# Ninth convolution tap of two pixel blocks in the two row halves of TensorE's array

## The chip, the cores and the metric

The kernel runs on one core of one Trainium2 chip. A core has TensorE (matrix multiply, PE in the profile; its weight loads are PEld), VectorE (DVE), ScalarE (ACT), GpSimd (POOL) and SyncE (SP, here the engine that issues transfers). Each engine works through its own list in order, and waits on semaphores that others raise. The metric is device microseconds of one whole launch, all eight images.

## The reference

The input is x, 8 images of 64 channels by 256 by 256, float32. There are two residual layers, each on a group-normalised copy of x. Layer 0 (1x1 convolution, depthwise convolutions, channel and spatial attention) is not touched. Layer 1 is where the change is:

```
hidden = einsum('bchw,oc->bohw', gn(x), w_hidden)          # 64 -> 304 channels
hdw    = depthwise 3x3 convolution of hidden, zero-padded   # 304 channels
q, k, v, v_value = split(hdw, 4)                            # 76 channels each
qf, kf, vf = rfft2 of every 8x8 patch of q, k, v            # vf scaled by fft_param
out1 = irfft2(|vf|    * e^{i(arg qf - arg kf)})
out2 = irfft2(|qf kf| * e^{i arg vf})
out3 = irfft2(|qf kf| * e^{i(arg qf - arg kf)})
cat  = [v_value * layernorm(out_j) for j in 1, 2, 3]
x    = x + einsum('bchw,oc->bohw', cat, w_proj)             # 228 -> 64 channels
```

## The kernel before, in words

Both layers loop over the images (`B` = 8). In layer 1 the 1x1 convolution and the 3x3 depthwise one are one dense convolution, 64 to 304 channels in nine taps, whose weights are the products w_hidden times tap. Pixels are the stationary operand (128 pixels, a block of two 8x8 patches, by the input channels) and weights the moving one (304 columns). A block's result has 128 partitions (pixels) and 304 columns, in one PSUM bank.

The contraction holds 64 channels for each of the 128 partitions' two halves, so a full matmul does two taps at once. `ynorm` holds the normalised rows: plane a = 0 has the image row above in partitions 0 to 63 and the row itself in 64 to 127, plane a = 1 the row below in both halves, the second shifted by one pixel. Three matmuls with `WA` (line 604) do six taps, one with `WB[:, 0]` (L605) two more, and one over 64 partitions with `WB[0:64, 1]` (L606) the ninth. In the trace each of these float32 matmuls is two passes, two weight loads and two MATMUL records.

Work goes in steps. A step (`layer1(m, s, g)` of each engine) takes one superblock of four blocks through the convolution, 128 steps to an image (`NSB`), 1024 in all, and does later stages for superblocks of one to five steps before. Only the order on each engine and the semaphores fix what runs when:

- TensorE: inverse DFT of superblock m-3 (`idft`, L586 and L587, banks 5 to 7); `conv` of m, blocks 0 to 3 in banks 0 and 1 by turns, each block waiting until the block two before was evicted (`hdw_done`); transposes of m-4 (`transpose_cat`, L627, banks 2 to 4); six DFT matmuls of m (`dft`, L614, banks 2 to 4, twice round), which wait for all four blocks to be evicted, and each for its bank (`ft_done`); projection of m-4 (`project`, L636, bank 2, the two halves of the output partitions in pairs).
- ScalarE: overflow masks of m-1 (L776, L779); eviction of block 0 (`evacuate`, L765, into `hdw`); a copy for m-3 (L786); block 1; three squares of m-3 (L795); block 2; the squares of the spectrum of m-1 (L800, L802); block 3; three transposed pieces (L810); the logarithm of the norms of m-1 (L813); six DFT evictions of m (L819); small functions (L825 to L834).
- GpSimd: three products for m-3 (L880); sums of the squares for m-1 (`n2`, L887); sums of logarithms (L891, L893); v times fft_param for m (L897).
- VectorE: normalising the next rows (L1244, in three of four steps), the residual add of m-5 (L1234), amplitudes of m-2, deviations of m-3, layernorm of m-4, the guards (L1149) and cross products of m-1.

`conv_done` counts finished blocks, and ScalarE evicts block q when it reaches that block's count. The functions that the change touches, and what calls them:

Of the kernel before, what the change touches and what calls it, by code (L numbers as in the profile page):

```python
# [18 lines left out]
ACT = mybir.ActivationFunctionType  # L19
# [3 lines left out]
HW = W // 2  # L23
# [6 lines left out]
E4 = 4 * E  # L30
# [3 lines left out]
BLK = 4  # L34
SBN = BLK * E
NSB = (H // P) * (W // (16 * BLK))
PROWS = H // P
SBROW = NSB // PROWS
LBODY = 8
# [9 lines left out]
def build(nc, B, io, out):  # L49
    ctx = ExitStack()  # L50
    with ctx:
        def sb(name, shape):
            return ctx.enter_context(nc.sbuf_tensor(name, shape, F32))

        def sem(name):
            return ctx.enter_context(nc.semaphore(name))
# [38 lines left out]
        WA = sb("WA", [128, 3, E4])  # L95
        WB = sb("WB", [128, 2, E4])
# [32 lines left out]
        def carve(parts, n):  # L129
            a = arena[0:parts, used[0]:used[0] + n]  # L130
            used[0] += n
            return a
# [5 lines left out]
        ynorm = carve(128, 2 * 2 * (W + 2) * P).rearrange("p (k a w r) -> p k a w r", k=2, a=2, r=P)  # L138
        ostage = carve(128, 2 * P * HW).rearrange("p (k r w) -> p k r w", k=2, w=HW)
        hdw = carve(128, 4 * BLK * E4).rearrange("p (k b n) -> p k b n", k=4, b=BLK)  # L140
# [29 lines left out]
        wdb = carve(128, 9 * E4).rearrange("p (t n) -> p t n", t=9)  # L170
        whT = carve(128, E4)
# [5 lines left out]
        psum = ctx.enter_context(nc.psum_tensor("psum", [128, 8, 512], F32))  # L177
# [50 lines left out]
        conv_done = sem("conv_done")  # L228
        hdw_done = sem("hdw_evacuated")
        dft_done = sem("dft_done")  # L230
        ft_done = sem("dft_evacuated")
# [62 lines left out]
        N_CHUNKS = RP // 8  # L294
        USES = 9 * NSB
        G_V, G_A, G_M = 26, 5, 10
        rows3 = (128, 128, E4 - 256)

        def tuse(m, s, k):


            return 9 * m - 12 + k if s < NSB else 9 * NSB - 12 + 3 * (m - NSB) + k

        def use(m, s, k):

            return 6 * m + k if s < 4 else 9 * m - 9 + k
# [147 lines left out]
        def _(pe):  # L454
            mm = nc.tensor.matmul
# [4 lines left out]
            for q in range(2):  # L460
                for j in range(3):
                    last = mm(psum[64 * q:64 * q + 64, 0, 0:1], pwT[0:64, j, :], dbc[0:64, j:j + 1],
                              start=(j == 0), stop=(j == 2))
# [3 lines left out]
            for k in range(6):  # L467
                mm(psum[:, 2 + k, 0:456], ones_row[:, :], wdrow[:, 456 * k:456 * k + 456],
                   start=True, stop=True).then_inc(p_setup, 1)
# [3 lines left out]
            with pe.Fori(0, B) as b:  # L473
# [68 lines left out]
                for ho in range(2):  # L542
# [3 lines left out]
                    for n in range(14):  # L546
                        a, dy = n // 7, n % 7
                        mm(psum[:, 4, 256 * ho:256 * ho + 256], band7[:, n, 128 - BAND_LO:256 - BAND_LO],
                           maps[:, a, ho, dy:dy + H], start=(n == 0), stop=(n == 13))
                    for n in range(14):  # L550
                        a, dy = n // 7, n % 7
# [26 lines left out]
                def idft(n, t):  # L578

                    pe.wait_ge(outs_done, b * NSB + n + 1)  # L580
                    for j in range(3):
                        if t >= 1:
                            pe.wait_ge(dev_done, b * 3 * NSB + 3 * n + (j - 2))
                        o = psum[:, 5 + j, 0:SBN]
                        z = cross[:, t % 2] if j == 2 else outs[:, t % 2, 2 * j:2 * j + 2]
                        mm(o, GR[:, :], z[:, 0, :], start=True, stop=False)  # L586
                        mm(o, GI[:, :], z[:, 1, :], start=False, stop=True).then_inc(idft_done, 1)  # L587

                def conv(n, t, row):

                    k = (t // SBROW) % 2
                    if t % SBROW == 0:
                        pe.wait_ge(yp_done, b * PROWS + row + 1)
                    for q in range(BLK):
                        if 4 * t + q >= 2:
                            pe.wait_ge(hdw_done, b * 4 * NSB + 4 * n + (q - 1))
                        c0 = HW * (q // 2) + 32 * (t % SBROW) + 16 * (q % 2)
                        o = psum[:, q % 2, 0:E4]

                        def pixels(half, a, dx):  # L600
                            return ynorm[0:64 * half, k, a, c0 + dx:c0 + dx + 16, :].rearrange("p w r -> p (w r)")

                        for dx in range(3):
                            mm(o, pixels(2, 0, dx), WA[:, dx, :], start=(dx == 0), stop=False)  # L604
                        mm(o, pixels(2, 1, 0), WB[:, 0, :], start=False, stop=False)  # L605
                        mm(o, pixels(1, 1, 2), WB[0:64, 1, :], start=False, stop=True).then_inc(conv_done, 1)  # L606

                def dft(n, t):

                    pe.wait_ge(hdw_done, b * 4 * NSB + 4 * n + 4)  # L610
                    for k in range(6):
                        if 6 * t + k >= 3:
                            pe.wait_ge(ft_done, b * USES + use(n, t, k) - 2)
                        mm(psum[0:NF2, 2 + k % 3, 0:SBN], (FR, FI)[k % 2][:, :],  # L614
                           hdw[:, t % 4, :, (k // 2) * E:(k // 2) * E + E],
                           start=True, stop=True).then_inc(dft_done, 1)

                def transpose_cat(n, t, m, s):

                    pe.wait_ge(cat_done, b * NSB + n + 1)  # L620
                    pe.wait_ge(vcp_done, b * NSB + n + 1)
                    if t >= 1:
                        pe.wait_ge(res_done, b * NSB + n)
                    pe.wait_ge(ft_done, b * USES + tuse(m, s, 2) - 2)
                    for k, rows in enumerate(rows3):
                        for q in range(BLK):
                            last = nc.tensor.transpose(psum[0:rows, 2 + k, 128 * q:128 * q + 128],  # L627
                                                       cat[:, t % 2, q, 128 * k:128 * k + rows], ident)
                        last.then_inc(dft_done, 1)

                def project(n, t, m, s):

                    pe.wait_ge(ft_done, b * USES + (use(m, s, 3) if s < NSB else tuse(m, s, 2)) + 1)
                    for k, rows in enumerate(rows3):
                        for h in range(2):
                            last = mm(psum[64 * h:64 * h + 64, 2, 0:256], WP[0:rows, k, :],  # L636
                                      catT[0:rows, k, 256 * h:256 * h + 256], start=(k == 0), stop=(k == 2))
                    last.then_inc(proj_done, 1)

                def layer1(m, s, g):  # L640
                    if 3 <= s < NSB + 3:
                        idft(m - 3, s - 3)
                    if s < NSB:
                        conv(m, s, m // SBROW if isinstance(m, int) else g * 2 + (s % LBODY) // SBROW)
                    if s >= 4:
                        transpose_cat(m - 4, s - 4, m, s)
                    if s < NSB:
                        dft(m, s)
                    if s >= 4:
                        project(m - 4, s - 4, m, s)  # L650

                bodies(pe, layer1, NSB, 4, LBODY)


        @block.scalar
        def _(act):
            fn = nc.scalar.activation
            with act.Fori(0, B) as b:
# [101 lines left out]
                def evacuate(n, t, q):  # L760
                    act.wait_ge(conv_done, b * 4 * NSB + 4 * n + (q + 1))
                    if t >= 4 and q == 0:
                        act.wait_ge(vv_done, b * NSB + n - 3)
                        act.wait_ge(vcp_done, b * NSB + n - 3)
                    fn(hdw[:, t % 4, q, :], psum[:, q % 2, 0:E4], ACT.Copy).then_inc(hdw_done, 1)  # L765

                def layer1(m, s, g):
                    n, t, k = m - 1, s - 1, (s - 1) % 2
# [12 lines left out]
                    if s < NSB:  # L781
                        evacuate(m, s, 0)
# [5 lines left out]
                    if s < NSB:  # L788
                        evacuate(m, s, 1)
# [6 lines left out]
                    if s < NSB:  # L796
                        evacuate(m, s, 2)
# [106 lines left out]
        def _(dve):  # L904
            v = nc.vector
# [27 lines left out]
            for tap in range(9):  # L933
                at = (tap // 3 + 1) * 5 + tap % 3 + 1
# [13 lines left out]
            for q, row, other in ((0, 0, 3), (1, 4, 1)):  # L948
                v.tensor_copy(PW5[64 * q:64 * q + 64, 64 * q:64 * q + 64], pwT[64 * q:64 * q + 64, 2, :])
                half = slice(64 * q, 64 * q + 64)  # L950
# [16 lines left out]
            for q in range(2):  # L967
                v.tensor_tensor(WB[64 * q:64 * q + 64, 0, :], whT[64 * q:64 * q + 64],
                                wdb[64 * q:64 * q + 64, 6 + q, :], ALU.mult)
            v.tensor_tensor(WB[0:64, 1, :], whT[0:64], wdb[0:64, 8, :], ALU.mult)  # L970

            for matrix, factor in ((FR, -SCALE), (FI, -SCALE), (GR, SCALE ** -2), (GI, SCALE ** -2)):
                v.tensor_scalar(matrix[:, :], matrix[:, :], factor, None, ALU.mult)
# [11 lines left out]
            with dve.Fori(0, B) as b:  # L985
                dve.wait_ge(image_done, b + 1)
                at = [0]
# [29 lines left out]
                with dve.Fori(0, N_CHUNKS // 4) as i:  # L1017
                    for k in range(4):
                        dve.wait_ge(x_in_sems[k], b * 128 + i * 32 + 32)
                        for u in range(4):  # L1020
                            t = i * 16 + (4 * k + u)
# [320 lines left out]
```

## Time and profile before

Three timed runs took 31212.81, 31222.33 and 31237.30 us (median 31222.33). The profiled execution took 31272.32 us, its span (first to last instruction) is 31270.7 us, and the mean granted clock of TensorE is 0.952 of full speed.

| engine | busy us | share of the span | instructions |
|---|---|---|---|
| PE (matmul) | 27707.1 | 89% | 108858 |
| DVE | 25719.3 | 82% | 38255 |
| ACT | 16897.8 | 54% | 33368 |
| POOL | 12122.9 | 39% | 8196 |

The shares are means over both layers. An image takes some 3900 us, of which layer 1 has about 2800: the first convolution matmul of layer 1 is at 1146 us, the last at 31198 us. In tables of instructions a row gives the line of the kernel, the engine and the operation, what is written from what, the shape and how many there were; matmul ends are modelled, so the starts of matmuls are the firmer numbers.

### The profile page before, as it was taken

What the parts mean: (1) busy time and instruction counts of PE and PEld (TensorE: products, weight loads), DVE (VectorE), ACT (ScalarE), POOL (GpSimd) and SP (SyncE); (2) the same over time, 40 slices, a digit from 0 to 9 for tenths busy, and PEclk for the clock granted to TensorE, in tenths of its full rate; (3) what the DMA queues carried; (4) which work ended last, traced back from release to release, by engine and by line L of the source; (5) the groups of instructions that cost most, each with busy time, mean ns of one, the idle gap of its engine ahead of it and who ended that gap; (6) DMA issues with size and microseconds to landing.
All of it is one profiled execution on the core that took longest, in us unless ns stands there. A gap on an engine that the chain in (4) does not pass through costs nothing.

```text
span 31270.7 us, 398411 instructions
## 1 busy us (share of the span) xinstructions
PE 27707.1 (89%) x108858; PEld 16166.8 (52%) x108858; DVE 25719.3 (82%) x38255; ACT 16897.8 (54%) x33368; POOL 12122.9 (39%) x8196
## 2 busy tenths in 40 slices
PE   7799987999879998799987999879998799987999
PEld 3455534555345554455544555445554455544555
DVE  7688876888778887788877888778887788877888
ACT  4455554555555555555554555545555555554555
POOL 1344413444134441344414444144441444414444
PEclk9899988999889998899988999989999899998999
DMA  1211112111121111211112111121111211112111
GB/s 25 67 37 37 34 23 67 36 37 34 25 69 37 35 32 24 69 37 37 31 24 69 37 37 31 24 69 37 37 31 23 70 36 37 33 22 70 37 37 31
DMA packets 1035091, 1236.21 MB, mean 40 GB/s; under 512 B 47658, under 2 KB 966806, under 8 KB 966934
## 3 DMA queue, kind: packets, MB, share of 16 engines
q1 hardware_dynamic: 1033623, 1222.66, 16.8%
q14 instruction: 1282, 10.50, 0.1%
q8 instruction: 186, 3.05, 0.0%
HBM read 951.54 MB, written 270.86 MB: 39 GB/s over the span
## 4 chain that ended last, share of the span: by engine, by line
issue 45%; PE 27%; POOL 18%; ACT 4%; DMA 3%; SPq 1%; DVE 1%; ACTq 1%; POOLq 1%; DVEq 0%
PE psum L604 9%; POOL arena L880 5%; POOL arena L887 5%; PE psum L606 4%; POOL arena L897 3%; PE psum L605 3%; PE psum L614 3%; PE psum L586 2%; DMA x_scratch<-arena 2%; POOL arena L893 2%; PE psum L636 2%; PE psum L587 2%; ACT arena L813 2%; POOL arena L891 2%; POOL arena L848 2%
## 5 line engine op out<-in xcount | busy, mean ns | idle before, releaser
L880 POOL TENSOR_TENSOR arena<-arena 128x304 f32<-128x304 f32 x3072 | 4271.3, 1415 | 9865.8 <-ACT arena L795 9865.8
L604 PE MATMUL psum<-WA,arena 128*128 128x304 f32 x24576 | 7294.8, 433 | 194.6 <-DVE arena L1244 194.6
L765 ACT ACTIVATE arena<-psum 128x304 f32<-128x304 f32 x4096 | 1737.6, 424 | 8637.7 <-PE psum L606 8637.7
L604 PEld LDWEIGHTS psum<-WA,arena 128*128 128x128 f32 x24576 | 4421.3, 190 | 2683.7 <-issue 1469.2
L1058 DVE SCALAR_TENSOR_TENSOR arena<-arena,tap_w 128x512 f32<-128x512 f32 x4096 | 3094.7, 756 | 145.4
L606 PE MATMUL psum<-WB,arena 64*128 64x304 f32 x8192 | 3180.3, 468 | 0.0
L605 PE MATMUL psum<-WB,arena 128*128 128x304 f32 x8192 | 2767.6, 419 | 0.0
L614 PE MATMUL psum<-arena,FI 128*80 128x304 f32 x6144 | 2138.3, 430 | 609.1 <-ACT arena L819 609.1
L848 POOL TENSOR_TENSOR arena<-arena 128x512 f32<-128x512 f32 x512 | 652.5, 1274 | 5122.7 <-ACT arena L703 5122.7
L819 ACT ACTIVATE arena<-psum 80x304 f32<-80x304 f32 x6144 | 2342.0, 415 | 407.9 <-PE psum L614 218.2
L1149 DVE SCALAR_TENSOR_TENSOR arena<-arena 80x1216 f32<-80x1216 f32 (+1 forms) x2048 | 2480.0, 1251 | 41.4 <-ACT arena L776 41.4
L887 POOL TENSOR_TENSOR arena<-arena 80x912 f32<-80x912 f32 x1024 | 2413.6, 2357 | 173.5 <-ACT arena L802 173.3
L1244 DVE TENSOR_SCALAR arena<-arena,cols 64x2048 f32<-64x2048 f32 (+1 forms) x768 | 1728.0, 2252 | 877.2 <-DMA arena<-x_scratch 868.9
L586 PE MATMUL psum<-arena,GR 80*128 80x304 f32 x6144 | 2209.0, 441 | 26.8 <-issue 26.8
L897 POOL TENSOR_TENSOR arena<-arena,param 80x608 f32<-80x608 f32 x1024 | 1831.6, 1789 | 931.1 <-ACT arena L819 930.6
L614 PE MATMUL psum<-arena,FR 128*80 128x304 f32 x6144 | 2115.5, 426 | 18.3 <-ACT arena L765 18.3
L587 PE MATMUL psum<-arena,GI 80*128 80x304 f32 x6144 | 2102.5, 424 | 0.0
L683 ACT ACTIVATE arena<-psum,cols 64x512 f32<-64x512 f32 (+1 forms) x3312 | 2078.3, 650 | 32.2
L606 PEld LDWEIGHTS psum<-WB,arena 64*128 64x128 f32 x8192 | 1206.7, 185 | 1688.5 <-issue 1688.5
L1159 DVE TENSOR_TENSOR arena<-arena 80x1216 f32<-80x1216 f32 x1024 | 2075.2, 2027 | 0.0
L479 PE MATMUL psum<-cols,consts 128*128 128x1 f32 x128 | 37.5, 362 | 2142.1 <-DVE cols L998 2084.8
L1234 DVE TENSOR_TENSOR arena<-arena,psum 128x256 f32<-128x256 f32 x1024 | 430.5, 420 | 1765.3 <-PE psum L636 1748.9
(162 smaller groups left out, 51735.8 us busy)
## 6 DMA issues: line engine op xcount, KB each, us to landing
arena<-x_scratch SPq DMA_DIRECT2D x1024, 512.0 KB, 8.2
arena<-in_x SPq DMA_DIRECT2D x512, 512.0 KB, 6.8
x_scratch<-arena SPq DMA_DIRECT2D x256, 512.0 KB, 6.9
arena<-x_scratch SPq DMA_DIRECT2D x512, 256.0 KB, 4.0
out<-arena SPq DMA_DIRECT2D x512, 256.0 KB, 3.3
arena<-band_scratch SPq DMA_DIRECT2D x8, 1344.0 KB, 6.3
band_scratch<-arena SPq DMA_DIRECT2D x1, 1344.0 KB, 4.8
x_scratch<-padrow SPq DMA_DIRECT2D x16, 64.0 KB, 2.0
```

Of the source, the lines that this page charges most:

```text
L586: mm(o, GR[:, :], z[:, 0, :], start=True, stop=False)
L587: mm(o, GI[:, :], z[:, 1, :], start=False, stop=True).then_inc(idft_done, 1)
L604: mm(o, pixels(2, 0, dx), WA[:, dx, :], start=(dx == 0), stop=False)
L605: mm(o, pixels(2, 1, 0), WB[:, 0, :], start=False, stop=False)
L606: mm(o, pixels(1, 1, 2), WB[0:64, 1, :], start=False, stop=True).then_inc(conv_done, 1)
L614: mm(psum[0:NF2, 2 + k % 3, 0:SBN], (FR, FI)[k % 2][:, :], hdw[:, t % 4, :, (k // 2) * E:(k // 2) * E + E], start=True, stop=True).then_in ...
L819: fn(spec[:, s % 2, c, :], psum[0:NF2, 2 + c % 3, 0:SBN], ACT.Copy).then_inc(ft_done, 1)
L880: last = tt(dev[:, (s - 3) % 2, j], dev[:, (s - 3) % 2, j], hdw[:, (s - 3) % 4, :, 3 * E:E4], ALU.mult)
L887: tt(n2[:, :, :], sv[:, :, 0, :], sv[:, :, 1, :], ALU.add).then_inc(n2_done, 1)
L897: tt(v, v, param[:, :].unsqueeze(1).to_broadcast([NF2, 2 * BLK, E]), ALU.mult).then_inc(vpar_done, 1)
L1058: i = v.scalar_tensor_tensor(o, rows, tap_w[:, k:k + 1], o, ALU.mult, ALU.add)
L1149: v.scalar_tensor_tensor(z, over[:, k0:k1, :].rearrange(flat), THR, z, ALU.subtract, ALU.min).then_inc(done, 1)
```

## The change

The five matmuls of a block are regrouped by pairs of blocks. For a pair, the eight full matmuls come first, block by block, and then the two ninth taps, one block's in partitions 0 to 63 (as before) and the other's in partitions 64 to 127. Those read the lower half of `ynorm`'s plane 1, which is shifted by one pixel, so the offset is 1 in place of 2, and a copy of the ninth tap's weights that is now also made in partitions 64 to 127 of `WB`. As the two taps write different banks, the four blocks go to banks 0, 1, 4 and 0: block 2 to a bank that the DFT and the transposes use, block 3 to the bank of block 0. The waits follow: block 0 waits for the last block of the step before, block 1 for the one two before that, block 2 for the last DFT eviction of the step before, block 3 for block 0; and the transposes wait until block 2 has been evicted.

```
+        conv_bank = (0, 1, 4, 0)
...
-                def conv(n, t, row):
+                def conv(n, t, row, pair):
                     k = (t // SBROW) % 2
-                    if t % SBROW == 0:
+                    if t % SBROW == 0 and pair == 0:
                         pe.wait_ge(yp_done, b * PROWS + row + 1)
-                    for q in range(BLK):
-                        if 4 * t + q >= 2:
-                            pe.wait_ge(hdw_done, b * 4 * NSB + 4 * n + (q - 1))
-                        c0 = HW * (q // 2) + 32 * (t % SBROW) + 16 * (q % 2)
-                        o = psum[:, q % 2, 0:E4]
-
-                        def pixels(half, a, dx):
-                            return ynorm[0:64 * half, k, a, c0 + dx:c0 + dx + 16, :].rearrange("p w r -> p (w r)")
-
+
+                    def pixels(q, rows, a, dx):
+                        at = HW * (q // 2) + 32 * (t % SBROW) + 16 * (q % 2) + dx
+                        return ynorm[rows, k, a, at:at + 16, :].rearrange("p w r -> p (w r)")
+
+                    for h in range(2):
+                        q = 2 * pair + h
+                        o = psum[:, conv_bank[q], 0:E4]
+
+                        if q < 2 and t >= 1:
+                            pe.wait_ge(hdw_done, b * 4 * NSB + 4 * n - 2 * q)
+                        if q == 2 and t >= 1:
+                            pe.wait_ge(ft_done, b * USES + use(n - 1, t - 1, 5) + 1)
+                        if q == 3:
+                            pe.wait_ge(hdw_done, b * 4 * NSB + 4 * n + 1)
                         for dx in range(3):
-                            mm(o, pixels(2, 0, dx), WA[:, dx, :], start=(dx == 0), stop=False)
-                        mm(o, pixels(2, 1, 0), WB[:, 0, :], start=False, stop=False)
-                        mm(o, pixels(1, 1, 2), WB[0:64, 1, :], start=False, stop=True).then_inc(conv_done, 1)
+                            mm(o, pixels(q, slice(0, 128), 0, dx), WA[:, dx, :], start=(dx == 0), stop=False)
+                        mm(o, pixels(q, slice(0, 128), 1, 0), WB[:, 0, :], start=False, stop=False)
+
+                    for h in range(2):
+                        rows = slice(64 * h, 64 * h + 64)
+                        mm(psum[:, conv_bank[2 * pair + h], 0:E4], pixels(2 * pair + h, rows, 1, 2 - h), WB[rows, 1, :],
+                           start=False, stop=True).then_inc(conv_done, 1)
...
                 def transpose_cat(n, t, m, s):
...
                     pe.wait_ge(ft_done, b * USES + tuse(m, s, 2) - 2)
+                    if s < NSB:
+                        pe.wait_ge(hdw_done, b * 4 * NSB + 4 * m + 3)
...
                 def layer1(m, s, g):
+                    row = m // SBROW if isinstance(m, int) else g * 2 + (s % LBODY) // SBROW
...
-                        conv(m, s, m // SBROW if isinstance(m, int) else g * 2 + (s % LBODY) // SBROW)
+                        conv(m, s, row, 0)
+                        conv(m, s, row, 1)
...
                 def evacuate(n, t, q):
...
-                    fn(hdw[:, t % 4, q, :], psum[:, q % 2, 0:E4], ACT.Copy).then_inc(hdw_done, 1)
+                    fn(hdw[:, t % 4, q, :], psum[:, conv_bank[q], 0:E4], ACT.Copy).then_inc(hdw_done, 1)
...
-            v.tensor_tensor(WB[0:64, 1, :], whT[0:64], wdb[0:64, 8, :], ALU.mult)
+            for q in range(2):
+                v.tensor_tensor(WB[64 * q:64 * q + 64, 1, :], whT[64 * q:64 * q + 64],
+                                wdb[64 * q:64 * q + 64, 8, :], ALU.mult)
```

## Rows read from the trace of the kernel before

**Rows 1.** Groups by line, ACT, 1600 to 2000: count, busy us, mean ns, idle before.

```profile
L765 ACT ACTIVATE arena<-psum 128x304 f32<-128x304 f32 x73 | 31.0, 424 | 149.1 <-PE psum L606 149.1
```

**Rows 2.** Busy us by engine (PE, PEld, DVE, ACT, POOL), clock, DMA, same stretch.

```profile
1600.00:2000.00 400.00, 389.29 (x1622) 231.85 (x1621) 354.37 (x486) 227.75 (x483) 194.56 (x131) 1.00 0.14 32
```

**Rows 3.** Waits, same stretch: who for whom, us in total, times, longest.

```profile
POOL arena L880 <- ACT arena L795: 172.6, 18, 10.1
...
PE psum L614 <- ACT arena L819: 10.7, 19, 0.9
```

**Rows 4.** Timeline of PE over one step: start, length, what, idle before.

```profile
2494.05 1.70 PE L604 MATMUL psum<-WA,arena 128*128 128x304 f32 x6
2495.59 0.68 PE L605 MATMUL psum<-WB,arena 128*128 128x304 f32 x2
2496.20 0.78 PE L606 MATMUL psum<-WB,arena 64*128 64x304 f32 x2
2496.90 1.80 PE L604 MATMUL psum<-WA,arena 128*128 128x304 f32 x6
...
2505.05 0.78 PE L606 MATMUL psum<-WB,arena 64*128 64x304 f32 x2
2505.75 1.53 PE L627 MATMUL psum<-consts,arena 128*128 128x128 f32 x12
2507.12 0.72 PE L614 MATMUL psum<-arena,FR 128*80 128x304 f32 x2
...
2509.40 0.74 PE L614 MATMUL psum<-arena,FI 128*80 128x304 f32 x2 [0.54 <-ACT arena L819]
...
2511.09 1.66 PE L636 MATMUL psum<-arena,WP 128*64 128x256 f32 x12
2512.69 0.78 PE L586 MATMUL psum<-arena,GR 80*128 80x304 f32 x2
...
2515.86 0.42 PE L604 MATMUL psum<-WA,arena 128*128 128x304 f32 x1
```

**Rows 5.** Timeline of ACT over the same step.

```profile
2497.47 0.45 ACT L786 ACTIVATE arena<-arena 128x304 f32<-128x304 f32 x1
...
2500.28 1.14 ACT L795 ACTIVATE arena<-arena 128x304 f32<-128x304 f32 x3
2502.91 0.42 ACT L765 ACTIVATE arena<-psum 128x304 f32<-128x304 f32 x1 [1.49 <-PE psum L606]
2503.23 1.20 ACT L800 ACTIVATE arena<-arena 80x1216 f32<-80x1216 f32 x1
2504.34 0.70 ACT L802 ACTIVATE arena<-arena 80x608 f32<-80x608 f32 x1
2505.86 0.42 ACT L765 ACTIVATE arena<-psum 128x304 f32<-128x304 f32 x1 [0.82 <-PE psum L606]
2506.45 1.55 ACT L810 ACTIVATE arena<-psum 128x512 f32<-128x512 f32 x3 [0.16 <-PE psum L627]
2508.08 0.96 ACT L813 ACTIVATE arena<-arena 80x912 f32<-80x912 f32 x1
2508.95 1.02 ACT L819 ACTIVATE arena<-psum 80x304 f32<-80x304 f32 x3
2510.18 1.44 ACT L819 ACTIVATE arena<-psum 80x304 f32<-80x304 f32 x3 [0.21 <-PE psum L614]
```

**Rows 6.** Timeline of POOL over the same step.

```profile
2501.49 4.24 POOL L880 TENSOR_TENSOR arena<-arena 128x304 f32<-128x304 f32 x3 [9.27 <-ACT arena L795]
2505.70 2.35 POOL L887 TENSOR_TENSOR arena<-arena 80x912 f32<-80x912 f32 x1
```

**Rows 7.** Line 887 over the run: ns min/median/max; who waited for it.

```profile
L887 POOL TENSOR_TENSOR arena<-arena x1024: 2104/2352/3350, 1170.5 to 31219.6; 80x912 f32<-80x912 f32 x171
...
  ACT arena L813: 180.2, 371
```

**Rows 8.** Timeline of PE, 2511.098 to 2511.103: the projection's first passes.

```profile
2511.09 0.44 PE L636 MATMUL psum<-arena,WP 128*64 128x256 f32 x2
```

**Rows 9.** Busy us by engine as in the second group, 920 to 960 us.

```profile
920.00:960.00 40.00, 27.96 (x144) 20.35 (x144) 33.87 (x54) 30.10 (x53) 22.50 (x18) 0.79 0.00 0
```

## The prediction

> **What bounds the kernel now.** Three views, in this order: the groups by line for a steady stretch of layer 1, its waits, and the timeline engine by engine over one step. The groups give the pace: 73 evictions of convolution blocks in 400 us, four to a step, so 18.25 steps and 21.9 us a step [rows 1]. In the same stretch TensorE is busy 389 of 400 us and VectorE 354 [rows 2]. That invites the reading "TensorE bound: whatever it saves is gained". The waits say what else is there: TensorE has one stall a step, 10.7 us over 19, in front of a DFT matmul (L614) and behind ScalarE's eviction L819; and GpSimd stands idle each step until ScalarE's L795 [rows 3]. So one must see how the loop closes. I lay one step from its first convolution matmul (2494.05, called 0) to the next (2515.86): 21.81 us [rows 4]. The reader should see in it: four blocks, of which the last three are 2.95 long ((2505.05 - 2496.20)/3); transposes at 11.70; DFT from 13.07, its fourth matmul stalled until 15.35; projection at 17.04; inverse DFT at 18.64.
>
> On ScalarE [rows 5] the order is fixed: eviction of block 2, the spectrum's squares (L800, L802), eviction of block 3, three transposed pieces (L810), the logarithm L813, then the DFT evictions L819. The logarithm reads the sums that GpSimd's L887 makes out of the squares. Here L887 started (2505.70) right after the three products L880 [rows 6], long after the squares were done (2504.34 + 0.70 = 2505.04). L813 began at 14.03, when L887 ended (2508.05) and L810 had ended too (2508.00). Over the run ScalarE waited for L887 in 371 of 1024 steps [rows 7]: TensorE, ScalarE's pieces and GpSimd are nearly level.
>
> **The change, part by part.** The array's own time first. A matmul over all 128 rows takes 1.54/3 = 0.513 us (L604's three, 2494.05 to 2495.59). From L605 to the 64-row ninth tap L606 it is 0.61, from L606 to the next matmul 0.70, and the first matmul after it carries another 0.10 (2.95 - 0.70 - 0.61 - 1.54) [rows 4]: a change between 128 and 64 rows costs some 0.2 us each way.
>
> What a pair of ninth taps costs no row of this kernel shows for row halves. The lower end is the price of one tap, as each half still streams its own two passes; the upper end is one after the other, 0.51 more. The nearest row is the projection L636, whose two matmuls go into the two column halves: its second pass is on the array 0.01 us after the first (two passes in 0.44 us, where one takes 0.43), and its 12 passes take 1.60 us to the next line's start, where 12 in sequence at 256/304 of 0.257 would take 2.60 [rows 4, 8]. I take the pair at the price of one tap. The Trainium skill ("TensorE: Matmul & The Clock Gate", Measured speedup vs the span model) gives 3.07 times for four row tiles, not 4; an estimate from it puts a pair at 1.026/1.54 = 0.67 us in place of 0.51, 0.31 us a step later, which would make the forecast below 32,070 us. No run here shows row tiles, so the L636 row decides.
>
> Convolution after, from 0: block 0 four matmuls 2.05; block 1 up to its ninth tap 3 x 0.513 + 0.61 = 2.15; the pair 0.70, to 4.90; block 2 2.05 + 0.10 = 2.15; block 3 2.15; the second pair starts at 9.20 and ends with the tap's 0.78 at 9.98. The next matmul could come at 9.90 where it was 11.70. So 1.80 us of TensorE goes: two taps and four changes of rows.
>
> **New waits.** Block 0 now wants block 3 of the step before evicted: done at 2506.28, 9.6 us before it is asked for [rows 5]; nothing. Block 2 wants the last DFT eviction: done at 2510.18 + 1.44 = 2511.62, 4.2 us before even block 0; nothing. Block 3 wants eviction 0: conv pair 0 ends at 4.98, eviction by 5.43, block 3 starts at 7.05; nothing, covered by block 2's four matmuls. The transposes want eviction 2. This cannot start before 9.98, because block 2 now ends with block 3. It ends at about 10.43, so transposes start at 10.5 and not 9.90: 0.6 us in which the DFT, the projection and ScalarE's L810 queue behind. Taken at nothing, since a later stall covers it (next); without that cover it would cost its 0.6.
>
> **What is late next.** The reordering moves block 2's eviction from 8.86 (2502.91) to 10.01, and everything ScalarE has behind it moves with it. Step by step, each gap as in rows 4 to 6: eviction 2 starts 0.03 after its tap's end, 10.01; L800 0.32 later, 10.33; L802 1.11 later, 11.44; its end 0.70 later, 12.14. GpSimd starts 0.07 after a ScalarE end (2501.42 to 2501.49): 12.21. It is free then: pair 0 ends at 4.98, two evictions at 0.42 and the copy L786 at 0.45 bring L795 to no later than 6.3, its 1.14 to 7.4, L880's 4.21 to 11.7. L887 takes 2.35 (median 2352 ns, least 2104 [rows 7]): 14.56. L813 0.03 later, 14.59, where it was 14.03. First L819 0.87 later, 15.46; fourth DFT matmul 0.45 later, 15.91, where it was 15.35. The other route, eviction 3 and L810, ends by 12.14 + 0.42 + 1.63 = 14.2, so it does not decide. DFT matmuls 0 to 2, freed by L810's pieces, are over by 14.6. From the fourth DFT matmul to the next step's first matmul it is 2515.86 - 2509.40 = 6.46, which nothing touches.
>
> So the new loop is 9.98 + 0.03 + 2.13 + 0.07 + 2.35 + 0.03 + 0.87 + 0.45 + 6.46 = 22.37 us. TensorE's 1.80 us turns into idle time in front of the transposes and the DFT. Against the step shown that is 0.56 longer, against the mean of 21.9 0.47; I take 0.52. With 1024 steps: +530 us. The edit to the weights is one more 64x304 operation before the loop, under 1 us; VectorE (19.4 us a step by rows 1 and 2) stays below the loop. The profiled execution took 31,272 us and would take 31,800; it lies 0.16% above the median of the runs, so I carry the difference over: 31,222 + 530 = 31,750 us. Handoffs and GpSimd's spread are worth 0.15 us a step either way: own range 31,600 to 31,900.
>
> **Rivals.**
> A. The array does not do what the change says: the halves run in sequence. Each pair is 0.51 longer, and both lie ahead of eviction 2: 0.52 + 1.03 = 1.55 us a step, 32,810; half an overlap, 32,280. For it: no row-half pair in the trace. Against: L636. Chance 12%.
> B. Faster. Place: ScalarE and GpSimd between 9.98 and 14.59. If L887 ceased to decide, L813 would start behind L810; evictions back to back overlap by 0.1, so that is 12.04 + 0.32 + 1.45 = 13.8, the loop 21.6, and the time 0.3 us x 1024 lower, 30,910. It decides once L887 ends by 14.0, so 0.56 us must go out of eviction 2, squares and sum; or out of the three changes of rows ahead of eviction 2, which hold just 0.58 by rows 4. Against: L800, L802 and L887 are queued by order and cannot start sooner than block 2's eviction. Even TensorE at no cost for the pair leaves 21.6, so the 1.8 us x 1024 that a TensorE bound promises (29,400) has no support. Chance 10%.
> C. Level: both effects cancel within a tenth of a us a step, 31,160 to 31,280. Chance 5%.
> D. The granted clock falls. From 920 to 960 us TensorE was busy 70% and the granted clock was 0.79, a mix of 2.4 and 1.2 GHz; in layer 1 it was 1.00 at 97% [rows 2, 9]. After the change the busy share would be about (21.3 - 1.8)/22.4 = 87%. At a mean clock of 0.95 the 16.4 us of TensorE in the loop grow by 0.86: 32,630. The Trainium skill (the same page, Loop structure matters more than you think) says idle gaps between bursts bring the lower clock back; the row of 920 to 960 agrees. But the longest new gap is some 1.4 us ahead of the fourth DFT matmul. Chance 4%.
>
> **How the numbers follow.** Forecast 69%, A 12%, B 10%, C 5%, D 4%. A measurement of this kernel tells about 0.2% from no change (60 us). Slower by more than that: forecast, A, D and a little of C, 0.85; within it 0.05; faster 0.10. The range 31,450 to 32,300 holds the forecast with its tails, half of A's overlap cases and D's milder ones, some 8 in 10.
>
> **What would show it.** Right: the two ninth taps of a pair start within 0.02 us; a new wait of TensorE's transposes for an eviction, 0.6 us; the fourth DFT matmul behind L819 at about 1.4 us a step instead of 0.56; GpSimd's L887 waiting for L802 in every step, ScalarE's L813 for L887 in nearly all of 1024; TensorE's busy time down by over 1 ms; 22.4 us a step. Wrong: L887 still starting right behind L880, a step under 21.9 us, or taps in a pair 0.5 us apart.

## The result, and the profile after

The changed kernel takes 32,681.09 us (four runs, 32,660 to 32,685) where the kernel before takes 31,229.82 (31,213 to 31,242): ratio 1.0464, 95% interval 1.0446 to 1.0482. It is slower, as forecast, but by 1451 us and not by 530. The profiled execution has a span of 32,682.8 us.

The page's head, TensorE first (busy us, share of the span, instructions):

```profile
span 32682.8 us, 400332 instructions
PE 26617.7 (81%) x108858; PEld 16021.9 (49%) x108858; DVE 24967.9 (76%) x38256; ACT 16525.0 (51%) x33368; POOL 11282.6 (35%) x8196
```

TensorE works 1089 us less and the span is 1412 us longer. The stretch of [rows 2] and the evictions of [rows 1], after:

```profile
1600.00:2000.00 400.00, 348.24 (x1513) 215.33 (x1512) 315.69 (x457) 205.40 (x450) 166.15 (x121) 0.97 0.14 33
```
```profile
L780 ACT ACTIVATE arena<-psum 128x304 f32<-128x304 f32 x68 | 28.4, 418 | 172.8 <-PE psum L616 172.8
```

68 evictions are 17 steps in 400 us, 23.5 us each, against 21.9. No engine is busy for 90% of it, and the granted clock is 0.97. But most steps are not that long. One step on TensorE, answering to [rows 4] (start, length, what, idle before):

```profile
2499.93 1.70 PE L611 MATMUL psum<-WA,arena 128*128 128x304 f32 x6
2501.47 0.67 PE L612 MATMUL psum<-WB,arena 128*128 128x304 f32 x2
2501.98 1.70 PE L611 MATMUL psum<-WA,arena 128*128 128x304 f32 x6
2503.52 0.68 PE L612 MATMUL psum<-WB,arena 128*128 128x304 f32 x2
2504.12 0.78 PE L616 MATMUL psum<-WB,arena 64*128 64x304 f32 x4
2504.83 1.80 PE L611 MATMUL psum<-WA,arena 128*128 128x304 f32 x6
...
2509.12 0.78 PE L616 MATMUL psum<-WB,arena 64*128 64x304 f32 x4
2510.41 1.53 PE L640 MATMUL psum<-consts,arena 128*128 128x128 f32 x12 [0.51 <-ACT arena L780]
2512.91 0.74 PE L625 MATMUL psum<-arena,FR 128*80 128x304 f32 x2 [0.96 <-ACT arena L825]
...
2515.61 0.74 PE L625 MATMUL psum<-arena,FI 128*80 128x304 f32 x2 [0.94 <-ACT arena L834]
...
2522.07 1.70 PE L611 MATMUL psum<-WA,arena 128*128 128x304 f32 x6
```

The reader should see three things. L616 has four passes in the 0.78 us that L606 needed for two, and from the pair to the next matmul it is 0.71 us (2504.12 to 2504.83) where [rows 4] have 0.70 behind a single tap: a pair costs what one tap did. The second pair starts at 9.19 (2509.12 - 2499.93), forecast 9.20. And behind it are three stalls (0.51, 0.96 and 0.94 us) where there was one. The step is 22.14 us. ScalarE and GpSimd in the same step, answering to [rows 5, 6]:

```profile
2509.94 0.42 ACT L780 ACTIVATE arena<-psum 128x304 f32<-128x304 f32 x1 [2.75 <-PE psum L616]
2510.26 1.21 ACT L815 ACTIVATE arena<-arena 80x1216 f32<-80x1216 f32 x1
2511.36 0.70 ACT L817 ACTIVATE arena<-arena 80x608 f32<-80x608 f32 x1
2511.97 0.41 ACT L780 ACTIVATE arena<-psum 128x304 f32<-128x304 f32 x1
2512.27 1.54 ACT L825 ACTIVATE arena<-psum 128x512 f32<-128x512 f32 x3
2514.29 0.96 ACT L828 ACTIVATE arena<-arena 80x912 f32<-80x912 f32 x1 [0.47 <-POOL arena L902]
2515.16 1.02 ACT L834 ACTIVATE arena<-psum 80x304 f32<-80x304 f32 x3
```
```profile
2507.27 3.99 POOL L895 TENSOR_TENSOR arena<-arena 128x304 f32<-128x304 f32 x3 [10.02 <-ACT arena L810]
2512.14 2.12 POOL L902 TENSOR_TENSOR arena<-arena 80x912 f32<-80x912 f32 x1 [0.88 <-ACT arena L817]
```

GpSimd's sum (now L902) no longer follows its products; it waits 0.88 us for the squares, and the logarithm (L828) waits for it. That is the loop that was forecast.

The rest of the time is in one step of eight, at the turn of TensorE's loop. TensorE there (the second and third row are the first two passes of the inverse DFT), and busy time and clock of 22 us ahead of it, over it and behind it:

```profile
1854.40 1.66 PE L649 MATMUL psum<-arena,WP 128*64 128x256 f32 x12
1858.82 0.87 PE L587 MATMUL psum<-arena,GR 80*128 80x304 f32 x1 [2.76 <-issue]
1862.64 0.88 PE L587 MATMUL psum<-arena,GR 80*128 80x304 f32 x1 [2.96 <-issue]
1863.31 1.22 PE L588 MATMUL psum<-arena,GI 80*128 80x304 f32 x2
1864.33 1.22 PE L587 MATMUL psum<-arena,GR 80*128 80x304 f32 x2
```
```profile
1834.00:1856.00 22.00, 19.60 (x88) 12.13 (x88) 17.04 (x26) 11.64 (x26) 9.08 (x8) 1.00 0.01 3
1856.00:1878.00 22.00, 16.28 (x46) 10.66 (x45) 13.63 (x25) 4.12 (x8) 1.17 (x2) 0.69 0.63 146
1878.00:1900.00 22.00, 19.59 (x89) 12.16 (x88) 14.05 (x25) 11.91 (x26) 7.50 (x8) 1.00 0.00 1
```

TensorE stands twice, 2.76 and 2.96 us, released by "issue": the profile shows nothing on another engine that it waits for. Then two matmuls of two passes each start 1.02 us apart (1863.31 to 1864.33) where it was 0.51. The granted clock fell from 2.4 to 1.2 GHz within the first stall and came back between 1870 and 1872; the mean over the 22 us is 0.69:

```profile
1856.00:1858.00 2.00, 0.06 (x2) 0.00 (x0) 1.86 (x5) 0.00 (x0) 0.47 (x1) 0.98 0.02 4
1858.00:1860.00 2.00, 0.87 (x1) 0.29 (x1) 1.77 (x4) 1.50 (x2) 0.00 (x0) 0.50 0.87 202
1870.00:1872.00 2.00, 2.00 (x6) 1.37 (x5) 1.88 (x4) 0.00 (x0) 0.00 (x0) 0.61 1.04 234
```

Such a step takes 32.7 us from its transposes to the next ones, 10.6 more than its neighbours, and there are 14 to an image, 112 in all: 1190 us. The list of DMA queues names the cause to test. The instruction queue q8 (transfers, MB, share of time), before and after:

```profile
q8 instruction: 186, 3.05, 0.0%
```
```profile
q8 instruction: 1158, 18.97, 0.3%
```

The same queue in one turn of the changed kernel, 1853 to 2041 us:

```profile
q8 instruction: 9, 0.15, 0.3%
```

Nine transfers of 16 KB in each of 112 turns are 1008, and with the 150 that E1 will be left with they are the 1158: TensorE's loop body is fetched anew every time it goes round.

### The profile page after: what moved, and what is told of

It reads as the page before. It is cut to its first block, busy times and chain, and to the rows that moved or that the text cites. A ratio compares the mean times of both kernels' runs of the same rounds, so it can differ in the third digit from the quotient of the medians.

```text
span 32682.8 us, 400332 instructions
## 1 busy us (share of the span) xinstructions
PE 26617.7 (81%) x108858; PEld 16021.9 (49%) x108858; DVE 24967.9 (76%) x38256; ACT 16525.0 (51%) x33368; POOL 11282.6 (35%) x8196
## 3 DMA queue, kind: packets, MB, share of 16 engines
q8 instruction: 1158, 18.97, 0.3%
## 4 chain that ended last, share of the span: by engine, by line
issue 61%; POOL 28%; ACT 4%; DMA 3%; PE 2%; POOLq 1%; SPq 1%; DVE 1%; ACTq 0%; DVEq 0%
POOL arena L895 9%; POOL arena L902 7%; POOL arena L912 4%; POOL arena L906 4%; ACT arena L828 3%; POOL arena L908 2%; DMA x_scratch<-arena 2%; POOL arena L863 2%; PE psum L565 1%; SPq L378 0%; ACT arena L749 0%; PE psum L533 0%; SPq L385 0%; PE psum L611 0%; POOLq L910 0%
## 5 line engine op out<-in xcount | busy, mean ns | idle before, releaser
L895 POOL TENSOR_TENSOR arena<-arena 128x304 f32<-128x304 f32 x3072 | 3973.8, 1319 | 11259.0 <-ACT arena L810 11259.0
L611 PEld LDWEIGHTS psum<-WA,arena 128*128 128x128 f32 x24576 | 4685.9, 194 | 2179.0 <-issue 738.8
L587 PE MATMUL psum<-arena,GR 80*128 80x304 f32 x6144 | 2396.5, 470 | 678.4 <-issue 678.4
L902 POOL TENSOR_TENSOR arena<-arena 80x912 f32<-80x912 f32 x1024 | 2170.8, 2120 | 1164.0 <-ACT arena L817 1163.7
L1166 DVE SCALAR_TENSOR_TENSOR arena<-arena 80x1216 f32<-80x1216 f32 (+1 forms) x2048 | 2265.7, 1146 | 30.2 <-ACT arena L791 30.2
L588 PE MATMUL psum<-arena,GI 80*128 80x304 f32 x6144 | 2269.9, 454 | 0.0
L640 PE MATMUL psum<-consts,arena 128*128 128x128 f32 (+1 forms) x12288 | 1606.8, 282 | 641.3 <-ACT arena L780 503.4
L1215 DVE TENSOR_REDUCE arena<-psum 128x4 f32<-128x304 f32 x3072 | 1435.7, 467 | 688.8 <-PE psum L588 688.1
L912 POOL TENSOR_TENSOR arena<-arena,param 80x608 f32<-80x608 f32 x1024 | 1609.7, 1572 | 845.7 <-ACT arena L834 820.6
L587 PEld LDWEIGHTS psum<-arena,GR 80*128 80x128 f32 x6144 | 1180.2, 203 | 1446.7 <-issue 1206.2
```

Source lines behind the costliest of these rows:

```text
L611: mm(o, pixels(q, slice(0, 128), 0, dx), WA[:, dx, :], start=(dx == 0), stop=False)
L895: last = tt(dev[:, (s - 3) % 2, j], dev[:, (s - 3) % 2, j], hdw[:, (s - 3) % 4, :, 3 * E:E4], ALU.mult)
L902: tt(n2[:, :, :], sv[:, :, 0, :], sv[:, :, 1, :], ALU.add).then_inc(n2_done, 1)
L912: tt(v, v, param[:, :].unsqueeze(1).to_broadcast([NF2, 2 * BLK, E]), ALU.mult).then_inc(vpar_done, 1)
L1166: v.scalar_tensor_tensor(z, over[:, k0:k1, :].rearrange(flat), THR, z, ALU.subtract, ALU.min).then_inc(done, 1)
```

## The experiments

Each ratio is against runs of the kernel before on the same chip. Times are medians.

**Place and length of the loop's code.** TensorE's body of layer 1's loop has 1541 instructions before and 1557 after, by the records of one turn in the two traces: the changed waits bring two more register instructions a step.

E1, padded:

```
             pe.wait_ge(packed, 16 * len(packs))
+            for _ in range(96):
+                pe.wait_ge(setup_done, 1)
```

> The changed kernel with 96 waits that are always met, ahead of the loop over the images on TensorE: they become 48 instructions and move everything behind them, the body of layer 1's loop unchanged. In the changed kernel seven of eight steps take 22.14 us and the one in which TensorE's loop of eight steps goes round takes 32.7, with 1158 instruction transfers of 16 KB on one queue where the kernel before has 186. Theory (place of the loop): the body, 1557 instructions where it was 1541, ends just behind a boundary of 256 instructions, so that its start has to be fetched again at each turn; moved by 48 it ends ahead of one. All steps 22.1 us, under 250 transfers, 112 x 10.6 = 1190 us less: 31,490 us, 0.8% above the kernel before. Rival 1 (length of the body, wherever it lies): no effect, 32,680. Rival 2 (the long step comes from data: rows loaded every eight steps): no effect, 32,680.

31,531 us, ratio 1.0088 (1.0074 to 1.0102), steps of 22.14 to 22.3 us and none long; the queue:

```profile
q8 instruction: 150, 2.46, 0.0%
```

48 instructions that do nothing take 1150 us off. The DMA share of 0.63 over the long step is rows of the image on the data queue, and E1 has the same traffic (0.62, the first row below) with the clock at 1.00 and no stall; the second row is its stretch from 1600:

```profile
1834.00:1856.00 22.00, 19.58 (x89) 12.13 (x89) 19.01 (x27) 12.17 (x27) 9.42 (x8) 1.00 0.62 144
1600.00:2000.00 400.00, 355.99 (x1590) 221.64 (x1589) 338.32 (x485) 215.19 (x469) 180.87 (x127) 1.00 0.14 32
```

Both rivals fall, and what is left above the kernel before, 288 us, is the loop through ScalarE and GpSimd alone.

E2, the kernel before with a longer body:

```
+                    if 8 <= s < NSB:
+                        pe.wait_ge(hdw_done, b * 4 * NSB + 4 * m - 4)
+                        pe.wait_ge(hdw_done, b * 4 * NSB + 4 * m - 8)
                     if s < NSB:
                         conv(m, s, m // SBROW if isinstance(m, int) else g * 2 + (s % LBODY) // SBROW)
```

> The kernel before with two waits that are always met added ahead of the convolution in each step of TensorE's loop: 16 instructions more, so its body is 1557 instructions long and starts at the same place as in the changed kernel; nothing else of the change is in it. Theory (place of the end of the loop): every eighth step 10 us longer, some 1100 transfers on the instruction queue, 31,230 + 1190 = 32,400 us. Rival (the long steps come from the new order of the convolution or its waits): no effect, 31,230 to 31,260.

32,284 us, ratio 1.0333 (1.0317 to 1.0349), every eighth step 32.3 us, 1158 transfers. Nothing of the convolution's new order is needed for the long steps.

E8 to E11 move the kernel before by 4, 8, 12 and 16 instructions, E12 to E15 the changed one by 16, 4, 252 and 228, all by the edit of E1 with two waits for each instruction (the 96 waits of E1 are 48 records on TensorE).

> The kernel before with 8 waits that are always met ahead of the loop over the images on TensorE: 4 instructions, nothing else. The loop body of layer 1 then ends at instruction 4044 of TensorE's program, where it is 4040 in the kernel before (no long steps), 4056 in the changed one and in the lengthened one (long steps), 4104 in the padded one (none). Theory (a boundary of 256 instructions lies between 4040 and 4056): either it is passed, and then every eighth step is 10 us longer, 32,280 us, from four instructions that do nothing; or it lies behind 4044, and the time is that of the kernel before, 31,240. Rival (length alone): 31,240.

> The kernel before moved by 8 instructions (16 waits that are always met, ahead of the loop over the images on TensorE). Theory (blocks of 256): the body of 1541 instructions is 6 blocks and 5 instructions, so it touches 8 blocks and not 7 only in five neighbouring places of 256. The runs so far put the boundary that matters between 4044 and 4056, so that of shifts by 8, 12 and 16 one, or two next to each other, have long steps (32,270 us, some 1150 transfers on the instruction queue) and the others none (31,210 us, 150 to 190 transfers). Rival 1 (every end behind the boundary has them): from some shift on all, 16 for certain. Rival 2 (length of the body alone): none.

> As the shift by 8, with 12 instructions (24 waits). Theory: one of the shifts by 8, 12 and 16, or two neighbours, at 32,270 us, the others at 31,210. Rival 1: all from some shift on. Rival 2: none.

> As the shift by 8, with 16 instructions (32 waits). Theory: one of the shifts by 8, 12 and 16, or two neighbours, at 32,270 us, the others at 31,210. Rival 1: this one for certain. Rival 2: none.

> The changed kernel moved by 16 instructions (32 waits), its body 1557 long. Theory: 1557 is 6 blocks and 21 instructions, so 21 neighbouring places have long steps; with the boundary between 4044 and 4056 shift 0 is among them and shift 48 is not. At 16 the start is at 2515, and the boundary six blocks ahead lies between 2508 and 2520: long steps (32,680 us) if the shift by 16 of the kernel before has them too or the shift by 12 has none, else 31,510 us. Rival (a fixed small shift cannot matter): 32,680.

> The changed kernel moved by 4 instructions (8 waits that are always met, ahead of the loop over the images on TensorE). The earlier shifts of the kernel before, by 4 to 16, had 150 instruction transfers where it has 186 at its own place, so the place itself is at the edge: read so, a block of 256 begins between 2500 and 2503 of TensorE's program, and the end of the loop of the kernel before lies 1 to 4 instructions behind another six blocks on. Theory (the turn of the loop costs a fetch when the body touches an eighth block by more than a few instructions): started at 2503 the body lies in seven blocks; 31,510 us and 150 transfers. Rival (the length, or a shift of more than a few instructions needed): 32,680 us, 1158 transfers.

> The changed kernel moved by 252 instructions: with blocks of 256 this is a shift by -4, so the start is in the block before and the end 13 to 16 instructions into an eighth. Theory: the long steps are back, 32,680 us, over 1100 transfers. Rival (any forward shift clears it, for instance because the set-up code is longer): 31,510 us, 150 transfers.

> The changed kernel moved by 228 instructions, with blocks of 256 a shift by -28: the start is in the block before, the end some 8 instructions ahead of the eighth block. Theory: no long steps, 31,510 us, 150 transfers. Rival (another period than 256, or long steps for every start in that block): 32,680 us.

| kernel | loop starts at | ends at | q8 transfers | us |
|---|---|---|---|---|
| before | 2499 | 4040 | 186 | 31,230 |
| after | 2499 | 4056 | 1158 | 32,681 |
| E2 before, longer | 2499 | 4056 | 1158 | 32,284 |
| E8 to E11 before, +4 to +16 | 2503 to 2515 | 4044 to 4056 | 150 each | 31,199 to 31,219 |
| E13 after, +4 | 2503 | 4060 | 150 | 31,535 |
| E12 after, +16 | 2515 | 4072 | 150 | 31,524 |
| E1 after, +48 | 2547 | 4104 | 150 | 31,531 |
| E15 after, +228 | 2727 | 4284 | 151 | 31,529 |
| E14 after, +252 | 2751 | 4308 | 1159 | 32,665 |

Starts and ends are counted in the program as built; the traces confirm the two lengths and the shifts, not the absolute places, and only differences enter the argument. The first guess, a boundary just ahead of 4056, was wrong: one of the shifts by 8, 12 and 16 should have brought long steps and none did. The kernel before then showed where the edge is. Its 186 transfers are 36 more than those of its shifted copies, and in its trace these are four turns with nine transfers each; the same four steps take 32.5 to 33.8 us, with the stalls of the changed kernel, and the other 108 turns have neither. One of the four on TensorE, in the kernel before:

```profile
2178.66 0.52 PE L586 MATMUL psum<-arena,GR 80*128 80x304 f32 x1 [3.62 <-issue]
2182.55 0.87 PE L586 MATMUL psum<-arena,GR 80*128 80x304 f32 x1 [3.38 <-issue]
```

So it stands at the edge itself, as if the boundary were just behind its start, at 2500 to 2503. E13 to E15 were laid out on that reading, and all three came as it said. Read so, a body that lies in seven blocks of 256 is kept over all turns; one that reaches 13 to 20 instructions into an eighth (the changed kernel, E2, E14) is fetched again at every turn; and the kernel before, 1 to 4 instructions into it, in four turns of 112. Nothing between 4 and 13 was run, and what picks the four turns is open. Four instructions in the set-up decide some 1150 us (32,681 to 31,535).

**The row halves.** E4, padded as E1, with both taps of a pair in partitions 0 to 63:

```
-                        rows = slice(64 * h, 64 * h + 64)
-                        mm(psum[:, conv_bank[2 * pair + h], 0:E4], pixels(2 * pair + h, rows, 1, 2 - h), WB[rows, 1, :],
+                        rows = slice(0, 64)
+                        mm(psum[:, conv_bank[2 * pair + h], 0:E4], pixels(2 * pair + h, rows, 1, 2), WB[rows, 1, :],
```

> The changed kernel with the same 96 waits ahead, and both ninth taps of a pair in partitions 0 to 63, so that the array must take them one after the other. Theory (two row halves run side by side, and what ends the second pair later ends the step later): each pair 0.51 us longer, the step 22.14 + 1.03 = 23.2 us, 32,540 us. Rival (the halves give nothing): as the padded kernel, 31,490. Rival (the pair's length is hidden behind other waits): under 31,800.

32,039 us, 22.65 us a step. The second pair and eviction 2, TensorE and ScalarE:

```profile
2614.52 1.29 PE L618 MATMUL psum<-WB,arena 64*128 64x304 f32 x4
```
```profile
2615.33 0.42 ACT L782 ACTIVATE arena<-psum 128x304 f32<-128x304 f32 x1 [3.25 <-PE psum L618]
```

In sequence the pair takes 1.29 us, in the two halves 0.78: the halves save the whole second tap. The step grew by 0.51 and not by 1.03, and the rows say why: block 2's tap is the first of its pair, and eviction 2 starts 0.81 us after the pair begins, while block 3's tap is still on. Only the first pair's length counts, so the loop holds and the expectation had counted one pair too many.

**The loop through ScalarE and GpSimd.** E3, padded as E1, with ScalarE's order turned:

```
-                    if s < NSB:
-                        evacuate(m, s, 2)
                     if new:
                         act.wait_ge(guard_qk, b * NSB + n + 1)
...
                         fn(squares[:, 4:6, :], spec[:, k, 4:6, :], ACT.Square).then_inc(sq_done, 1)
+                    if s < NSB:
+                        evacuate(m, s, 2)
```

> The changed kernel with the same 96 waits ahead, and on ScalarE the squares of the spectrum moved ahead of the eviction of block 2. Theory (the loop runs through eviction 2, squares, GpSimd's sum, logarithm, fourth DFT matmul): the squares end at about 9.8 us of the step instead of 12.1, the sum then waits for GpSimd's products (to about 11.3) and not for ScalarE, ends at 13.5 instead of 14.3, and a step takes 21.3 us instead of 22.14: 30,600 to 30,700 us, 2% under the kernel before. Rival (TensorE's own order and its waits for the evictions set the step): as the padded kernel, 31,490.

31,235 us, ratio 0.9997 (0.9988 to 1.0006) to the kernel before and 296 us under E1; the median step is 21.8 us. GpSimd in one step that starts at 2500.90:

```profile
2508.24 4.26 POOL L897 TENSOR_TENSOR arena<-arena 128x304 f32<-128x304 f32 x3 [9.26 <-ACT arena L812]
2512.46 2.35 POOL L904 TENSOR_TENSOR arena<-arena 80x912 f32<-80x912 f32 x1
```

The right direction, a third of the size (some 840 us were expected): the sum now waits for the products, which take 4.26 and not 3.99 here, and itself takes 2.35 again. So E5 moved GpSimd's sum (L887) ahead of its products (L880) as well, E6 made both moves in the kernel before, and E7 paired only blocks 0 and 1, with the sum moved; all three have the 96 waits. The sum's move, and then E7's own edit:

```
+                    if 0 <= t < NSB:
+                        pool.wait_ge(sq_done, b * NSB + n + 1)
...
+                        tt(n2[:, :, :], sv[:, :, 0, :], sv[:, :, 1, :], ALU.add).then_inc(n2_done, 1)
                     if 3 <= s < NSB + 3:
                         pool.wait_ge(dsq_done, b * 3 * NSB + 3 * m - 6)
...
                     if 0 <= t < NSB:
-                        pool.wait_ge(sq_done, b * NSB + n + 1)
...
-                        tt(n2[:, :, :], sv[:, :, 0, :], sv[:, :, 1, :], ALU.add).then_inc(n2_done, 1)
                         pool.wait_ge(ln_done, b * NSB + n + 1)
```
```
-        conv_bank = (0, 1, 4, 0)
+        conv_bank = (0, 1, 0, 1)
...
+                        if 4 * t + q >= 2:
+                            pe.wait_ge(hdw_done, b * 4 * NSB + 4 * n + (q - 1))
...
+                        if pair == 1:
+                            mm(o, pixels(q, slice(0, 64), 1, 2), WB[0:64, 1, :], start=False,
+                               stop=True).then_inc(conv_done, 1)
+
+                    for h in range(2 if pair == 0 else 0):
```

> The kernel of the run with the squares first (paired taps, 96 waits ahead, squares ahead of eviction 2), with GpSimd's sum of the squares moved ahead of its three products as well. With the squares first alone the step stayed at 21.7, because the products (7.3 to 11.6 us of the step) and then the sum (to 13.9) decide the logarithm. Theory (that chain is the bound): the sum now runs from 9.8 to 12.1, the logarithm waits for the transposed pieces at 12.8, the fourth DFT matmul comes at 14.1, and with the 6.46 us from there to the next step a step takes 20.5 to 20.9 us: 29,900 to 30,300 us. Rival (VectorE, full in three of four steps at 21.7 while it shares time with GpSimd): 21.5 to 21.8 us, 31,000 to 31,250.

> The kernel before, its convolution unchanged, with the same 96 waits, the squares ahead of eviction 2 and GpSimd's sum ahead of its products: the two moves without the paired taps. Theory (TensorE and ScalarE's route eviction 3, pieces, logarithm are the bound here, at 13.84 where it was 14.03 or later): 21.6 us a step, 30,900 to 31,000 us, and so the paired taps are worth 0.8 to 1.1 us a step once the chain is out of the way. Rival (the moves alone give all the gain): as the run with the sum first.

> Only blocks 0 and 1 share the two row halves; blocks 2 and 3 run as in the kernel before, in banks 0 and 1 and without the transposes' wait; 96 waits ahead; GpSimd's sum ahead of its products; ScalarE's order as before. The convolution takes 10.8 us (11.7 before, 9.9 with two pairs), eviction 2 starts at 8.0. Theory (what counts is when eviction 2 and the sum come): squares to 9.8 behind VectorE's guard, sum to 12.1, pieces from 11.5 to 13.0, fourth DFT matmul at 14.3, step 20.7 us, 30,100 us. Rival (VectorE with GpSimd): 21.5 us, 31,000.

| kernel | us | ratio to before | us a step |
|---|---|---|---|
| E5 both pairs, both moves | 30,398 | 0.9740 (0.9726 to 0.9753) | 21.1 |
| E6 no pairs, both moves | 30,943 | 0.9913 (0.9900 to 0.9927) | 21.6 |
| E7 first pair, sum moved | 30,790 | 0.9865 (0.9850 to 0.9880) | 21.4 |

E5 beats both kernels, by 2.6% the one before, and lies 100 us above the range expected. E6 came as expected, 269 us under the kernel before: that is the two orders alone. Against E6 the pairs are then worth 545 us, 0.53 us a step where 0.8 to 1.1 was expected, out of the 1.80 that TensorE saves. E7 missed its 30,100 by 690 us and came nearer to its rival; with one order turned and one pair it still beats E6, and what holds it at 21.4 was not followed. What E5 waits for at 21.1, in the 400 us from 1600 (busy us by engine, then the waits):

```profile
1600.00:2000.00 400.00, 371.30 (x1669) 233.82 (x1668) 370.49 (x508) 228.31 (x491) 165.45 (x132) 1.00 0.17 40
```
```profile
PEld psum L642 <- ACT arena L782: 31.9, 19, 2.5
ACT arena L815 <- DVE arena L1169: 31.0, 19, 2.5
PE psum L642 <- ACT arena L782: 22.7, 19, 2.0
```

VectorE is busy 370 of 400 us, the squares (L815) now wait 1.6 us a step for its guards, and eviction 2 and the transposes behind them. That speaks for the rival of that expectation; it is read from the waits, and no run tries it.

## Why the prediction was wrong, point by point

- **The array's time: right.** Pairs at the price of one tap, second pair at 9.19 where 9.20 was forecast, four passes in 0.78 us; the 0.31 us a step of the other estimate did not come. Rival A fell (E4), and its price was too high: it counted both pairs, and in E4 only the first one lengthened the loop, 0.51 us a step and not 1.03.
- **What is late next: right in every step of the chain, mis-sized in one term.** Eviction 2 at 10.01 (forecast 10.01), squares' end 12.13 (12.14), sum's start 12.21 (12.21). The sum took 2.12 us and not 2.35, so the logarithm came at 14.36 and not 14.59, and the step at 22.14 and not 22.37. Of the stalls, the transposes wait 0.51 (0.6 forecast) and the fourth DFT matmul 0.94 and not 1.4, as the first DFT matmul now waits too, 0.96. Against the mean of before that is some 0.3 us a step instead of 0.52: E1 measures 288 us where 530 was forecast. The price of 2.35 was read off steps in which the sum starts right behind the products; in the changed kernel it starts alone, and so it does in E5, where its mean is 2.12 again.
- **New waits: failed, and this is the step that missed.** It asked of each wait when its semaphore comes, and priced it at nothing where the event is early. It did not count the wait as instructions. Two a step are 16 in the body of eight, the body reached into an eighth block of 256, and each turn of the loop then costs 10.6 us: 112 x 10.6 = 1190 us, by E1 1150 of the 1451. The kernel before could have warned: q8 with 186 transfers, the loop of eight steps in its text, and in its trace the four long turns, one of them above. The prediction has no row on how long the body is or where it lies. The Trainium skill ("Runtime: NRT & Kernel Launch", Instruction fetch mechanics) says that instructions come in blocks of 16 KiB, 256 of them, and that a taken branch whose target is not in the current window of two pages has to wait for a fetch. The runs agree on the block (1158 transfers, 18.97 MB) and on the stall, and not on the two pages: that seven blocks are held and eight are not, for a body well under the 2048 instructions that the page gives TensorE, only the runs show (E1, E2, E13 to E15).
- **Rival D, the clock: it fell, for a reason that D did not have.** The new stalls in a common step do not lower it (1.00 in E1's stretch). The 5.7 us of idle time at a turn do, to 0.69 over 22 us, and that makes up most of the other half of the 10.6: from the third pass of the inverse DFT to block 1's first matmul it is 8.70 us (1863.31 to 1872.01) where E1 needs 4.60, and the two passes before it run at the lower clock too. In the changed kernel, and in E1:

```profile
1872.01 1.70 PE L611 MATMUL psum<-WA,arena 128*128 128x304 f32 x6
```
```profile
1856.59 0.68 PE L590 MATMUL psum<-arena,GI 80*128 80x304 f32 x2
1861.19 1.70 PE L613 MATMUL psum<-WA,arena 128*128 128x304 f32 x6
```

- **Rival B: its bound was not tried.** The 21.6 holds for ScalarE's order as it was, with both pairs and the sum out of the way, and no run has that: in E3 the sum still decides, behind the products, and E5 (21.1) has another order. The orders alone give 269 us (E6), and with them turned the pairs add 545 (E5).

Open: what makes the sum take 2.35 or 2.12 us, and the products 3.99 or 4.26. No run tries it.

## What to carry to other kernels

Before pricing a change at its time, count its instructions in the hardware loop that it sits in and where that loop lies: a few more waits can cost more than the work saved, and a few idle ones ahead of the loop can give it back. When work is regrouped so that results come in pairs, the first of the pair comes later than before; follow what was queued behind that first one. A saving on the busiest engine is worth what the longest loop through the others leaves of it: here less than nothing with the orders as they were, and with two of them changed a third.

## What the runs showed of the hardware that was not expected

- A TensorE loop of 1557 instructions is refetched at each turn (1158 transfers, 10.6 us a turn) or not at all (150), by a shift of four instructions; the kernel before, 1541 long, stood on that edge with 186, refetched in four turns of 112.
- Two float32 matmuls of 64 rows in the two row halves take 0.78 us together, as long as one; in the same half 1.29.
- The idle time of one turn, 5.7 us, is paid nearly twice: most of the other 4.9 of the 10.6 us is the lower clock that follows it, 4.1 in the stretch compared above.
